# Row maxima of an attention layer turned to rows by one matmul per half head and spread by two DMAs, with the products for maxima one slot earlier

## The diff under test

A half head's eight columns of maxima are turned by one matmul (`turn_max`) into eight rows of 128, VectorE copies these to `m_rows`, one DMA writes them to a line in DRAM, and a second one reads the line with a broadcast into 64 partitions of `mb`. The turn of the lower half stands in slot 10 of the head before, that of the upper half in slot 2 of the head itself (slot 5 in the first head). `MAX_AT` goes from 2 to 1, so that a head's products for maxima begin and end one slot earlier. On SyncE's queue the transfers for the upper half stand between the two halves of `shuffle`, those for the lower half behind `load_v`.

```diff
--- before.py
+++ after.py
@@ -108,21 +108,20 @@
 assert NM % 2 == 0
 HI_LAG, LO_LAG, LAG = 1, 2, 4
 NR = 4
-MAX_AT = 2
+MAX_AT = 1
 SPLIT_SLOT = 12
 PEEL = 7
 
-BANK_USES = {1: ("proj", 1, 3), 4: ("mb", 0, 2), 6: ("mb", 0, 3), 10: ("mb", 1, 0), 11: ("mb", 1, 1),
-             14: ("proj", 2, 0), 18: ("proj", 2, 1), 19: ("proj", 2, 2)}
+BANK_USES = {1: ("proj", 1, 3), 2: ("mt", 0, 1), 10: ("mt", 1, 0), 14: ("proj", 2, 0), 18: ("proj", 2, 1), 19: ("proj", 2, 2)}
 ODD_USES = {7: ("tr", 0, 0), 13: ("tr", 0, 1), 16: ("tr", 0, 2)}
 EVEN_USES = {5: ("tr", -1, 3), 7: ("v", 2, 0), 9: ("v", 2, 1), 13: ("v", 2, 2), 16: ("v", 2, 3)}
-FIRST_HEAD = {**BANK_USES, **EVEN_USES, 4: (None, 0, 0), 0: ("proj", 1, 0), 1: ("proj", 1, 1), 2: ("proj", 1, 2),
-              3: ("proj", 1, 3), 5: ("mb", 0, 2), 6: ("mb", 0, 3)}
+FIRST_HEAD = {**BANK_USES, **EVEN_USES, 0: ("proj", 1, 0), 1: ("proj", 1, 1), 2: ("proj", 1, 2),
+              3: ("proj", 1, 3), 5: ("mt", 0, 1)}
 
 ITEM_COUNTS = [2, 1, 2, 1, 1, 2, 2, 2, 2, 3, 2, 2, 1, 2, 2, 2, 1, 2, 2, 2]
 ITEMS_AT = [list(range(sum(ITEM_COUNTS[:k]), sum(ITEM_COUNTS[:k + 1]))) for k in range(NG)]
 assert sum(ITEM_COUNTS) == NM
-FIRST_COUNTS = [6, 5, 5, 5, 5] + [2] * 5 + [2, 2, 3, 2, 2, 2, 2, 3, 2, 2]
+FIRST_COUNTS = [6, 5, 5, 5, 5] + [2] * 5 + [2, 3, 3, 2, 2, 2, 3, 3, 2, 2]
 assert sum(FIRST_COUNTS[:5]) == NM - NM0 and sum(FIRST_COUNTS[5:]) == sum(ITEM_COUNTS[:NG - MAX_AT])
 
 
@@ -137,7 +136,7 @@
 
 
 
-LAST_FIRST_USE = ("mb", 0, 1)
+LAST_FIRST_USE = ("mt", 0, 0)
 
 
 def bank_use(u, heads=10 ** 9):
@@ -160,6 +159,7 @@
 
 
 def layer_kernel(nc, x, wq, wk, wv, wp, bp, rel_table, w_gate, w_up, w_down, out):
+    max_dram = nc.dram_tensor("max_scratch", (2, T), F16, kind="Internal").ap()
     band_dram = nc.dram_tensor("band_scratch", (2, H, LINE), F32, kind="Internal").ap()
     with ExitStack() as ctx:
         def sb(name, shape, dt=F32):
@@ -205,6 +205,7 @@
         mxp = sb("max_parts", [P, NT, 4])
         mxt = sb("max_tiles", [P, NT])
         m16 = sb("max16", [P, NT], F16)
+        m_rows = sb("max_rows", [NT // 2, 2, P], F16)
         mx_top = sb("mx_top", [P, 1])
         rden = sb("rden", [P, 2])
         id32 = sb("id32", [P, P])
@@ -287,7 +288,8 @@
         shuf = [sem(f"shuffled{c}") for c in range(2)]
         mx_filled, mx_reduced, m16_ready = sem("mx_filled"), sem("mx_reduced"), sem("m16_ready")
         mxt_ready = sem("mxt_ready")
-        mb_ready, mb_done = sem("mb_ready"), sem("mb_done")
+        mt_ready, mt_done = sem("mt_ready"), sem("mt_done")
+        max_out, mb_done = ([sem(f"{n}{half}") for half in range(2)] for n in ("max_out", "mb_done"))
         st_ready, exp_done, hi_done, lo_done = sem("st_ready"), sem("exp_done"), sem("hi_done"), sem("lo_done")
         pv_done, rden_ready, norm_done = sem("pv_done"), sem("rden_ready"), sem("norm_done")
         tr_ready, tr_done = sem("tr_ready"), sem("tr_done")
@@ -333,6 +335,20 @@
                              (mb[p][0:D], t_lo[0:D])):
                 sp.dma_start(dst[:, cols], src[:, cols]).then_inc(shuf[half], 16)
 
+        def write_max(sp, i, h, half):
+
+            sp.wait_ge(mt_done, at(i, h, 2, half + 1))
+            row = max_dram[h % 2, 1024 * half:1024 * half + 1024].rearrange("(t p) -> t p", p=P)
+            sp.dma_start(row, m_rows[:, half, :]).then_inc(max_out[half], 16)
+
+        def spread_max(sp, i, h, half):
+
+            sp.wait_ge(max_out[half], 16 * (2 * i + h + 1))
+            if h:
+                sp.wait_ge(st_ready, at(i, h - 1, NG, 1))
+            row = max_dram[h % 2:h % 2 + 1, 1024 * half:1024 * half + 1024]
+            sp.dma_start(mb[h % 2][D:P, 1024 * half:1024 * half + 1024], row.to_broadcast([D, 1024])).then_inc(mb_done[half], 16)
+
         def load_v(sp, i, h):
             p = h % 2
             sp.wait_ge(v_lo, NC4 * (i + h // 2 + 1))
@@ -344,6 +360,8 @@
         def fetch(sp, i, h, more=True):
 
             shuffle(sp, i, h, 0)
+            write_max(sp, i, h - 1, 1)
+            spread_max(sp, i, h - 1, 1)
             if more:
                 if h == 1:
                     sp.wait_ge(proj_ready, NC4)
@@ -352,6 +370,8 @@
                 load_w(sp, i, h + 1)
             shuffle(sp, i, h, 1)
             load_v(sp, i, h)
+            write_max(sp, i, h, 0)
+            spread_max(sp, i, h, 0)
 
 
         def misc_free(pe, i, event):
@@ -359,8 +379,8 @@
             kind, h, c = event
             if kind == "proj":
                 pe.wait_ge(qk_lo, at(i, h, NC4, c + 1))
-            elif kind == "mb":
-                pe.wait_ge(mb_done, at(i, h, NC4, c + 1))
+            elif kind == "mt":
+                pe.wait_ge(mt_done, at(i, h, 2, c + 1))
             elif kind == "v":
                 pe.wait_ge(v_lo, (i + h // 2) * NC4 + c + 1)
             else:
@@ -417,21 +437,18 @@
                                      start=False, stop=True)
             last.then_inc(mx_filled, 1)
 
-        def spread_max(pe, i, h, c):
-
-            pe.wait_ge(m16_ready, at(i, h, 2, c // 2 + 1))
-            for n in range(4):
-                t = 4 * c + n
-                last = pe.matmul(misc[:, P * n:P * n + P], m16[:, t:t + 1].to_broadcast([P, P]), id16[:],
-                                 start=True, stop=True)
-            last.then_inc(mb_ready, 1)
+        def turn_max(pe, i, h, half):
+
+            pe.wait_ge(m16_ready, at(i, h, 2, half + 1))
+            pe.matmul(misc[0:NT // 2, 0:P], m16[:, NT // 2 * half:NT // 2 * half + NT // 2], id16[:],
+                      start=True, stop=True).then_inc(mt_ready, 1)
 
         def scores(pe, i, h, g):
             p, b = h % 2, g % 2
             c, tiles = GROUPS[g]
             if h or g >= 2:
                 pe.wait_ge(exp_done, at(i, h, NG, g - 1))
-            pe.wait_ge(mb_done, at(i, h, NC4, c // 2 + 1))
+            pe.wait_ge(mb_done[c // 4], 16 * (2 * i + h + 1))
             for j, col, w in tiles:
                 q0 = 256 * c + 256 - w
                 o = st[b][:, col:col + w]
@@ -499,11 +516,11 @@
             v.scalar_tensor_tensor(v16[:, n:n + 8, D + 1:2 * D + 1], bank.rearrange("p (n d) -> p n d", d=D), V_SCALE,
                                    v16[:, n:n + 8, 0:D], ALU.mult, ALU.subtract).then_inc(v_lo, 1)
 
-        def keep_max(v, i, h, c):
-            v.wait_ge(mb_ready, at(i, h, NC4, c + 1))
+        def keep_max(v, i, h, half):
+            v.wait_ge(mt_ready, at(i, h, 2, half + 1))
             if h:
-                v.wait_ge(st_ready, at(i, h - 1, NG, 1))
-            v.tensor_copy(mb[h % 2][D:P, 512 * c:512 * c + 512], misc[D:P, 0:512]).then_inc(mb_done, 1)
+                v.wait_ge(max_out[half], 16 * (2 * i + h))
+            v.tensor_copy(m_rows[:, half, :], misc[0:NT // 2, 0:P]).then_inc(mt_done, 1)
 
         def keep_out(v, i, h, c):
             v.wait_ge(tr_ready, i * NC4 + ((h - 1) // 2 * NC4 + c + 1))
@@ -587,7 +604,7 @@
             v.tensor_reduce(mxt[:, rows], mxp[:, rows, :], AX.X, ALU.max).then_inc(mxt_ready, 1)
             v.wait_ge(mxt_ready, at(i, h, 2, half + 1))
             if h:
-                v.wait_ge(mb_ready, at(i, h - 1, NC4, 2 * half + 2))
+                v.wait_ge(mt_ready, at(i, h - 1, 2, half + 1))
             v.tensor_scalar(m16[:, rows], mxt[:, rows], 2.0 ** -21, None, ALU.mult, ALU.max, accum_out=mx_top[:]).then_inc(m16_ready, 1)
 
         def normalise(v, i, h, c):
@@ -622,7 +639,7 @@
                     max_fill(eng, i, head, n)
                 if use:
                     misc_free(eng, i, use_before(u, heads))
-                    {"proj": project, "mb": spread_max, "tr": turn_out, "v": project_v}[use[0]](eng, i, use[1], use[2])
+                    {"proj": project, "mt": turn_max, "tr": turn_out, "v": project_v}[use[0]](eng, i, use[1], use[2])
                 if old(LAG):
                     weigh(eng, i, *lagged(u, LAG))
                 for head, n in items[1:]:
@@ -653,7 +670,7 @@
                     if n in (NM0 - 1, NM - 1):
                         max_combine(eng, i, head, n // (NM - 1))
                 if use:
-                    {"proj": qk_low, "mb": keep_max, "tr": keep_out, "v": v_low}[use[0]](eng, i, use[1], use[2])
+                    {"proj": qk_low, "mt": keep_max, "tr": keep_out, "v": v_low}[use[0]](eng, i, use[1], use[2])
 
         def beside_last_head(engine, eng, u):
 
@@ -819,6 +836,8 @@
             shuffle(sp, 0, 0, 0)
             shuffle(sp, 0, 0, 1)
             load_v(sp, 0, 0)
+            write_max(sp, 0, 0, 0)
+            spread_max(sp, 0, 0, 0)
             fetch(sp, 0, 1)
             sp.wait_ge(w_place, 1)
             for n, w in enumerate((w_gate, w_up)):
@@ -828,6 +847,8 @@
             sp.dma_start(wraw[:, 6 * C:6 * C + I], w_down).then_inc(t_in, 16)
             for h in range(2, H):
                 fetch(sp, 0, h, more=h + 1 < H)
+            write_max(sp, 0, H - 1, 1)
+            spread_max(sp, 0, H - 1, 1)
             o = out[0].rearrange("(q t p) c -> q p t c", p=P, t=4)
             for c in range(NC4):
```

(8 more changed lines are left out.)

## The program it belongs to

```python
q = einsum('btc,hcd->bhtd', x, Wq); k, v likewise      # T = 2048, H = 16, D = 64
scores = einsum('bhtd,bhsd->bhts', q, k) / sqrt(D) + bias[None]
scores = where(causal, scores, -inf)
w = softmax(scores, axis=-1)                            # needs the maximum of each query's row
out = einsum('bhts,bhsd->bhtd', w, v)
x = layernorm(x + out.reshape(1, T, H * D) @ Wp + bp)
x = layernorm(x + ffn(x))                               # ffn: block-quantised gate, up and down
```

## Where the time went without the edit

| | |
|---|---|
| median of three executions | 921.94 us (920.37 to 922.76) |
| profiled execution | 921.53 us, span 919.7 us |
| PE busy | 796.5 us (87%) |
| DVE busy | 739.5 us (80%) |
| POOL busy | 658.1 us (72%) |
| ACT busy | 634.1 us (69%) |
| PE busy from 240 to 340 us | 95.63 us of 100, granted clock 1.00 |
| chain that ended last | PE 63%, DVE 27%, issue 6% |

### One profiled run, no edit

The page is one execution under the profiler, slowest core; times in us unless marked ns, Lnnn a source line. Parts: engine busy times, 40 slices in busy tenths (PEclk is TensorE's granted clock), DMA queues, the critical chain, the costliest instruction groups (busy, mean ns, idle before and its releaser), DMA issues.

```text
span 919.7 us, 27620 instructions
## 1 busy us (share of the span) xinstructions
PE 796.5 (87%) x11063; PEld 619.8 (67%) x11063; DVE 739.5 (80%) x1641; ACT 634.1 (69%) x814; POOL 658.1 (72%) x413
## 2 busy tenths in 40 slices
PE   3568999999999999999999999999999989777373
PEld 1337777777777777877777777777777777434242
DVE  4796888878888888888788878888888896588775
ACT  3346788787878787878788878877878877322220
POOL 3326788788878887888888787978797989224242
PEclk8699999999999999999999999999999999989766
DMA  8331122112212130213030303030303000000000
GB/s 250 93 91 30 40 60 59 40 48 51 72 27 66 33 86 14 77 22 96 3 91 7 97 3 96 2 97 1 97 2 94 2 1 2 1 0 1 12 12 23
DMA packets 65529, 43.72 MB, mean 48 GB/s; under 512 B 42652, under 2 KB 52860, under 8 KB 65404
## 3 DMA queue, kind: packets, MB, share of 16 engines
q1 hardware_dynamic: 64176, 41.35, 17.3%
q10 hardware_dynamic: 1228, 0.59, 0.2%
HBM read 7.16 MB, written 1.08 MB: 9 GB/s over the span
## 4 chain that ended last, share of the span: by engine, by line
PE 63%; DVE 27%; issue 6%; ACT 1%; SPq 1%; POOL 1%; DMA 0%; DVEq 0%; ACTq 0%; POOLq 0%
PE max_scores L405 11%; PE scoresT L439 9%; PE scoresT L440 9%; DVE max_parts L581 7%; PE out_acc L461 7%; PE out_acc L466 7%; PE out_acc L464 6%; PE misc L379 5%; DVE score_operands L506 3%; PE misc L389 2%; PE misc L425 2%; PE misc L474 2%; DVE qk_lo L568 2%; DVE probs L783 1%; DVE out_pair L602 1%
## 5 line engine op out<-in xcount | busy, mean ns | idle before, releaser
L562 POOL TENSOR_TENSOR probs_parts<-probs,probs_parts 128x1024 f16<-128x1024 f32 (+1 forms) x320 | 584.6, 1850 | 149.7 <-ACT probs_parts L541 149.7
L581 DVE TENSOR_REDUCE max_parts<-max_scores 128x1 f32<-128x512 f32 (+2 forms) x576 | 369.3, 656 | 61.7 <-PE max_scores L405 38.8
L534 ACT ACTIVATE probs<-scoresT 128x1024 f32<-128x1024 f32 (+1 forms) x320 | 286.3, 895 | 163.5 <-DVE scoresT L523 97.9
L541 ACT ACTIVATE probs_parts<-probs 128x1024 f16<-128x1024 f32 (+1 forms) x320 | 296.3, 926 | 0.0
L439 PE MATMUL scoresT<-score_operands 128*128 128x256 f16 (+1 forms) x1152 | 263.7, 268 | 5.6 <-DVE score_operands L506 3.5
L440 PE MATMUL scoresT<-score_operands 128*128 128x256 f16 (+1 forms) x1152 | 257.0, 268 | 0.0
L461 PE MATMUL out_acc<-v_head,probs_parts 128*128 128x65 f16 x2176 | 236.1, 193 | 7.3 <-DVE out_pair L602 3.1
L464 PE MATMUL out_acc<-v_head,probs_parts 128*128 128x65 f16 x2176 | 236.4, 193 | 0.0
L466 PE MATMUL out_acc<-v_head,probs_parts 128*128 128x64 f16 x2176 | 235.9, 195 | 0.0
L405 PE MATMUL max_scores<-score_operands 128*128 128x512 f16 (+3 forms) x640 | 215.5, 348 | 12.2 <-DVE max_parts L581 11.5
L461 PEld LDWEIGHTS out_acc<-v_head,probs_parts 128*128 128x128 f16 x2176 | 205.9, 98 | 25.2 <-issue 9.1
(11 more groups left out here) (155 smaller groups left out, 764.0 us busy)
## 6 DMA issues: line engine op xcount, KB each, us to landing
v_head<-v_then_out SPq DMA_DIRECT2D x16, 520.0 KB, 5.5
score_operands<-qk_hi SPq DMA_DIRECT2D x32, 256.0 KB, 3.3
score_operands<-qk_hi SPq DMA_DIRECT2D x64, 128.0 KB, 3.1
score_operands<-qk_lo SPq DMA_DIRECT2D x64, 128.0 KB, 3.0
probs<-band_scratch SPq DMA_DIRECT2D x1, 1152.0 KB, 7.4
probs_parts<-band_scratch SPq DMA_DIRECT2D x1, 1152.0 KB, 10.4
x_tokens<-in_L_attn_x_dram SPq DMA_DIRECT2D x4, 256.0 KB, 3.9
out_dram<-probs SPq DMA_DIRECT2D x4, 256.0 KB, 2.2
```

Source lines behind the costliest of these rows:

```text
L534: act.activation(pr[:, g % NR, 0:n], st[g % 2][:, 0:n], ACT.Exp, scale=exp_scale).then_inc(exp_done, 1)
L541: act.activation(ph[g % 4][:, 0:n], pr[:, g % NR, 0:n], ACT.Copy).then_inc(hi_done, 1)
L562: pool.tensor_tensor(pl[g % 4][:, 0:n], pr[:, g % NR, 0:n], ph[g % 4][:, 0:n], ALU.subtract).then_inc(lo_done, 1)
L581: v.tensor_reduce(dst, src, AX.X, ALU.max).then_inc(mx_reduced, 1)
```

## Forecast, written ahead of the run

From the second head on TensorE was taken to set the pace, its waits counting in full. Minus 28 us and plus 47 us gave about 19 us slower: 940 us predicted, range 914 to 958 us.

## Timing with the edit

The edit cost 2.7% of the run time.

The changed kernel took 945.92 us (945.65 to 947.47) against 922.35 us for the kernel before in the same comparison: a ratio of 1.0273, 95% interval 1.0253 to 1.0293. It is slower by 24 us.

What follows compares the result with a forecast made beforehand.

Steps and rivals of the forecast that it cites:

- The operands land after slot 1 wants them: Slot 1 of 14 heads: products for maxima wait about 1.7 us for the next head's operands, plus 24 us.
- What goes: Per head, spreading products go (12 us in all) and waits for copies (16 us counted), in sum minus 28 us.
- Two transfers in series between slots 2 and 6: Upper half's maxima land about 302 us, slot 6 scores start at 300.7 us: about 1 us in 15 heads, plus 15.
- The first head: In the first head both halves wait for two transfers with little to cover them, plus 8 us.
- The strongest way to the other side: Operands land before slot 1's products in most heads, transfers fit slots 2 to 6, only start pays: about 903 us; faster 0.20.

## Afterwards

### Why the prediction was right

The prediction was 940 us, slower, range 914 to 958 us; 945.9 us were measured. The main cause of the loss is the shift of the products for maxima from slot 2 to slot 1 (a head has 20 slots), where TensorE waits for the next head's operands. With everything else of the change in place and these products begun in slot 2, the kernel took 912.1 us, 34 us less than the changed kernel's 945.9 us and 1.1% less than before (0.9891, 0.9858 to 0.9924). Its waits for the operands fell from 28.6 to 1.1 us. With only this shift made, the kernel of before went from 921.6 to 972.8 us. The sum came near the time in part by luck, since terms that missed made up for each other.

- **The operands land after slot 1 wants them.** The step put the landing at 293.1 us against a product ready at 291.45 us, 1.7 us in 14 heads, 24 us. Measured: 14 waits of 1.48 to 2.52 us (nine of about 1.5 us), 24.3 us in sum. Both ends were rows of the trace, and the measured distance between the first issue and TensorE's readiness was nearly the same (3.8 against 3.95 us). What lets the queue begin was not the freed buffer, though: the first transfer started 0.03 us after VectorE had written the low part of a projection in slot 18, which in the changed kernel came 0.65 us after the last scores of the head and not 0.08 us. TensorE's next projection waits for the same low part, so the issue and the reader moved together and the wait kept its size. The Trainium skill, page "DMA: Bandwidth & Descriptors", section "Rules for kernel authors", advises to issue a transfer early, compute, and wait late. The traces agree: TensorE waited 28.6 us for the operands with the wait in slot 1 and 1.1 us with the wait in slot 2.
- **What goes.** The step counted 12 us of products and 16 us of waits for the 0.69 us copies. In the heads after the first, waits of 14.7 us went, and the products at the size foreseen: with the products for maxima in slot 2, TensorE was busy 9.6 us less in twelve heads, 0.8 us a head (in the changed kernel the lower clock hid some 3 us of it, and 9.9 us less were left over the whole span). The step that failed is that the waits would be gained: TensorE waited elsewhere instead. Even with the products in slot 2 it was idle for 24.9 us in these twelve heads, just as before. In the changed kernel the waits that came are mostly for VectorE. Products for maxima wait 8.0 instead of 3.5 us, the projections wait 6.3 us and the new single turns 4.0 us for the low parts of the projections, some 15 us in all. With the products in slot 2 the projections' wait is 0.5 us, so that part belongs to the shift: slot 18 then has two products for maxima, and VectorE reduces the second before it writes the low part.
- **Two transfers in series between slots 2 and 6.** The step took 5 to 6 us for the pair and 15 us of waits. The write took 1.2 us to the issue of the spread (121.38 to 122.58 us) and the spread 2.8 us more, 4.0 us. Waits of slot 6 came to 0.9 us in one head; the operands queued behind them were late for slot 7 by 4.4 us in seven heads. This term was mis-sized: 5 us instead of 15. But the slack was small: with the pair issued 3 us later the same scores waited 2.4 to 3.4 us in 14 heads, and the kernel took 1004.6 us.
- **The first head.** The step took 8 us. Two waits of 4.54 and 5.26 us came where 0.79 and 1.84 us had been, and the head ended 5.4 us later (111.78 against 106.36 us).
- **The clock.** It was no term of the sum. Two of the longer waits were followed by a fall from 2.4 to 1.2 GHz for about half of 6 us (granted 0.74 in both), some 3 us. It was small here, but it was worth about 11 us in the kernel of before with only the shift made, and about 22 us in the kernel with the pair of transfers issued later.
- **The sum.** The waits for transfers (+29.5 us), the first head (+5.4), the waits for VectorE (+15) and the clock (+3) less the copies' waits (-14.7) and the products (about -12 in those heads) give about +26 us, and smaller waits that came and went give about -3, so +23 us; +24 us were measured between the profiled executions (943.9 against 919.7 us). The forecast of +19 us was as near as that partly by luck: the pair of transfers (10 us too dear) and the first head (3 us too dear) nearly cancelled the missing waits for VectorE (15 us) and the missing clock (3 us).

The strongest way to the other side, operands in time and 903 us, would have needed what slot 2 gives: there the kernel took 912 us. The 903 us held 16 us for the waits for copies, of which nothing was gained in the heads, while the first head cost 5 us and not 8. Left open is why three to five of the 14 heads, in each of the four kernels with products in slot 1, wait 2.1 to 3.4 us there and the others 1.1 to 2.0 us. In the changed kernel the operands landed about 3.6 us after the last issue in the three such heads and about 2.7 us after it in the nine ordinary ones; what held them up was not tried.

### What to carry to other kernels

A change that removes work and also moves a consumer earlier is two changes: price each from the rows, above all the trigger of the operand's transfer against the new place of its reader; and look in the trace for which of the trigger's conditions comes last, since the change may move it. Here 9 us of gain stood against 34 us of loss for one slot. When a stage is paced by one engine in program order, a wait of 1.5 us a head counts in full, and waits taken off one place can come back at the next places where engines meet (here 24.9 us of idle time in twelve heads before and after). An order in a DMA queue is to be judged by when each entry's own condition is met, since an entry that waits holds up all behind it: at 120.49 us the upper half of the operands was ready in the changed kernel, and it was issued at 124.25 us, behind the two transfers for the maxima.

### What the runs showed of the hardware

- In the four kernels with products in slot 1, between 108 and 800 us, none of the 40 waits of TensorE of 1.11 to 1.88 us for a transfer in slot 1 was directly followed by a lower clock. Of the 30 waits of 1.97 to 3.39 us for a transfer, 24 were directly followed by some 3 us at 1.2 GHz. Length alone did not decide it: a wait of 1.97 us was followed by a fall, one of 3.39 us was not.
- In the kernel with two waits in each of 14 heads the mean clock over 720 us was 0.97, and it took 59 us more than the changed kernel for 35 us of added waits for transfers.
- A 2 KB write to DRAM from eight partitions released its reader 1.2 us after its issue in most heads, when the queue was quiet, and mostly 2.2 us after it when it was issued right behind five transfers of 128 and 256 KB.
- Two like transfers issued 0.64 us apart behind others landed only 0.35 us apart.
